# Two phases of a graph layer as one program: the second phase's setup placed inside the first phase's steps

### What is the reference?

```python
x = x + gnn(layernorm(x), adj)       # first phase
z = layernorm(x)                     # from here on: second phase
def gnn(x, adj):
    q, k, v = heads(x @ Wq + bq), heads(x @ Wk + bk), heads(x @ Wv + bv)   # 12 heads of 32
    s = where(adj > 0, q @ k.T / sqrt(32) + beta * adj, -9e15)
    return softmax(s) @ v
normed = ln(z, g1, b1)
scores = sigmoid(normed @ Wr + br)
idx = top_k(-scores, 10)             # 10 of 64 nodes of a graph
q, k, v = normed @ Wq + bq, normed @ Wk + bk, normed @ Wv + bv
attn_out = softmax(q @ k.T / sqrt(32)) @ v @ Wo + bo
pooled = sum(scores / sum(scores) * normed)
mix_out = (normed + scores * pooled) @ Wm + bm
h = z + where(in idx, attn_out, mix_out)
out = x + h + gelu(ln(h, g2, b2) @ W1 + bf1) @ W2 + bf2   # third phase
```

### Which lines change?

The two phase functions no longer open a program each. They return one function per engine; the second phase's are generators that stop at each `yield`, and the first phase's code calls `next(then)` at fixed places of its steps 9 to 15 to put the next piece of the second phase into that engine's queue. What is left of the generator follows the first phase's last step. The barrier between the two is gone, and semaphore waits on the first phase's progress stand where memory is used again; the on-chip memory is laid out by hand so that both phases fit. The pieces are: loads (steps 9, 13, 14), maxima (11, 12), all-reduce on GpSimd (13), first tokens and scales (14), bias products, row terms and weight splits (15).

In the first phase also: the mask is made in place with three dependent instructions, the low halves of step 0 are made on VectorE instead of GpSimd, and statistics and normalisation factors of steps 1 and 2 are made earlier.

Cut from the first phase (in the order of the file: sync, gpsimd, scalar, vector, tensor):

```diff
                 if ah.b < STEPS:
                     turn(ah)
+                if s.b in (9, 13, 14):
+                    next(then)
...
-                g.tensor_scalar(edge[:], adjb[:], betac[:, 0:1], None, ALU.mult)
-                g.tensor_scalar(neg[:], adjb[:], 0.0, MASKED, ALU.is_le, ALU.mult).then_inc(neg_done, 1)
-                pool.wait_ge(neg_done, s.i + 1)
-
-                reach(pool, s_evac, TILES * (s.i - 1))
-                g.tensor_tensor(mask[:, s.par], edge[:], neg[:], ALU.add).then_inc(mask_done, 1)
+                g.tensor_scalar(mask[:, s.par], adjb[:], betac[:, 0:1], None, ALU.mult).then_inc(neg_done, 1)
+                pool.wait_ge(neg_done, 2 * s.i + 1)
+                g.tensor_scalar(adjb[:], adjb[:], 0.0, MASKED, ALU.is_le, ALU.mult).then_inc(neg_done, 1)
+                pool.wait_ge(neg_done, 2 * s.i + 2)
...
                 if s.b == -1:
+                    ln(ah)
                     make_mask(nx)
...
-                if ah.b < STEPS:
+                if main and ah.b < STEPS:
                     ln(ah)
...
                     z_low(ah, 2)
                     z_low(ah, 3)
+                if s.b in (9, 13, 14, 15):
+                    next(then)
...
             ln(Step(0, 0))
-            for t in range(TILES):
-                z_low(Step(0, 0), t)
             pool.wait_ge(tops_done, NW + 1)
             g.partition_all_reduce(topa[:].rearrange("p a n -> p (a n)"), tops[:].rearrange("p a n -> p (a n)"),
                                    P, RMAX).then_inc(topall_done, 1)
+            ln(Step(0, 1))
...
                 if main:
                     exp(s, 0)
+                if s.b == STEPS - 1:
+                    next(then)
                 if proj:
                     proj_high(nx, 0)
                     proj_high(nx, 1)
                 if main:
                     pT_high(s, 0)
+                if s.b == STEPS - 1:
+                    next(then)
+                if main:
                     exp(s, 1)
+                if s.b == STEPS - 1:
+                    next(then)
                 if proj:
...
+                if s.b == STEPS - 1:
+                    next(then)
...
                 if main:
                     exp(s, 2)
+                if s.b == STEPS - 1:
+                    next(then)
                 if proj:
                     proj_high(nx, 6)
+                if s.b == STEPS - 2:
+                    next(then)
...
                 normalise(first, t)
-            for t in range(TILES):
                 z_high(first, t)
...
                     mask_scores(s, 1)
                 if tail:
                     divide(prev, 3)
+                if s.b == STEPS - 1:
+                    next(then)
...
                 if main:
                     pT_low(s, 0)
-                if norm:
+                if norm and ah.b > 1:
                     stats(ah)
+                if s.b >= STEPS - 2 and main:
+                    next(then)
                 if proj:
                     proj_low(nx, 2)
                 if main:
                     mask_scores(s, 2)
+                if s.b == STEPS - 1:
+                    next(then)
                 if proj:
                     proj_low(nx, 3)
+                if s.b in (11, 12, 14):
+                    next(then)
                 if main:
                     pT_low(s, 1)
                     divide(s, 0)
+                if s.b == STEPS - 1:
+                    next(then)
                 if proj:
                     proj_low(nx, 4)
                     proj_low(nx, 5)
+                if s.b in (11, 12, 14):
+                    next(then)
                 if main:
                     mask_scores(s, 3)
+                if s.b == STEPS - 1:
+                    next(then)
                 if proj:
                     proj_low(nx, 6)
                 if main:
                     divide(s, 1)
                 if proj:
                     proj_low(nx, 7)
+                if s.b in (11, 14):
+                    next(then)
                 if main:
                     pT_low(s, 2)
                 if proj:
                     proj_low(nx, 8)
                     proj_low(nx, 9)
+                if s.b == STEPS - 2:
+                    next(then)
+
+            def z_low(s, t):
+
+                dve.wait_ge(zh_done, TILES * s.i + t + 1)
...
+            for t in range(TILES):
+                z_low(first, t)
+            stats(Step(0, 1))
...
                 if tail:
                     pT(prev, 3)
                     pv(prev, 2)
+                if s.b == STEPS - 1:
+                    next(then)
...
                 if main:
                     pT(s, 0)
                     scores(s, 2)
+                if s.b == STEPS - 1:
+                    next(then)
...
```

From the second phase (same order):

```diff
             for n, t in enumerate((g1, b1, wr, bq, bk, bv, bo, bm)):
                 sp.dma_start(vcol[:, n, :], t.rearrange("(k p) -> p k", p=P), allow_slow_non_contiguous=True)\
                     .then_inc(vec_in, 16)
+            sp.wait_ge(gnn["wl"], 3)
             for n, w in enumerate((wq, wk, wv, wo, wm)):
                 sp.dma_start(wst[:, n], w.rearrange("(k p) n -> p k n", p=P)).then_inc(w_in[n], 16)
             sp.dma_start(cst[:], const_in).then_inc(cst_in, 16)
-            for t, r in ((b1row, b1), (wrow, wr)):
-                sp.dma_start(t[:], row(r).to_broadcast([P, D])).then_inc(row_in, 16)
             sp.dma_start(bcol_r[:], row(br).to_broadcast([P, 1])).then_inc(row_in, 16)
             for n, t in enumerate((bq, bo, bm)):
                 sp.dma_start(brow[:, n, :], row(t)).then_inc(brow_in, 16)
-            sp.dma_start(xin[:, 1], x1_v[1]).then_inc(x_in[1], 16)
+            yield
+
+            sp.wait_ge(gnn["zT"], gnn["turned"] * STEPS)
+            for t, r in ((b1row, b1), (wrow, wr)):
+                sp.dma_start(t[:], row(r).to_broadcast([P, D])).then_inc(row_in, 16)
+            sp.wait_ge(gnn["xres"], STEPS - 2)
+            sp.wait_ge(gnn["z"], TILES * (STEPS - 2))
+            load(0)
+            yield
+
+            sp.wait_ge(gnn["xres"], STEPS - 1)
+            sp.wait_ge(gnn["z"], TILES * (STEPS - 1))
+            load(1)
 
             def turn(s):
 
+                if s == 0:
...
             turn(0)
+            yield
...
-            for t in (qh, ql, qb):
+            for t in (qb, rbh, rbl, gh, gl, ch, cxh, cxl):
                 g.memset(t[:], 0.0).then_inc(zeroed, 1)
+            yield
+
+            pool.wait_ge(tops_done, NW + 1)
+            g.partition_all_reduce(topa[:], tops[:], P, RMAX).then_inc(topall_done, 1)
+            yield
+
             pool.wait_ge(const_set, 2)
             ln(0)
-            for t in (gh, gl, ch, cxh, cxl, rbh, rbl):
+            yield
+
+            pool.wait_ge(gnn["proj"], gnn["projections"] * STEPS)
+            for t in (qh, ql):
                 g.memset(t[:], 0.0).then_inc(zeroed, 1)
-            pool.wait_ge(tops_done, NW + 1)
-            g.partition_all_reduce(topa[:], tops[:], P, RMAX).then_inc(topall_done, 1)
+            yield
...
                 first_norm(0, t)
             for t in range(TILES):
                 z_high(0, t)
+            yield
+
             act.wait_ge(fold_done, 1)
             for n in ORDER:
-                if n == O:
-                    act.wait_ge(w_in[O], 16)
                 for k in range(KC):
                     s_.activation(wh[:, n, k, :], wst[:, n, k, :], ACT.Copy, scale=gs[:, n, k:k + 1]).then_inc(wh_done, 1)
+                yield
...
             tp = lambda n: topa[:, n:n + 1]
-            stats(0)
             dve.wait_ge(vec_in, 16 * NV)
             v.tensor_reduce(tops[:, NW:NW + NV], vcol[:], AX_X, ALU.max, apply_absolute_value=True).then_inc(tops_done, 1)
             for n in range(NW):
                 dve.wait_ge(w_in[n], 16)
                 v.tensor_reduce(tops[:, n:n + 1], wst[:, n].rearrange("p k n -> p (k n)"), AX_X, ALU.max,
                                 apply_absolute_value=True).then_inc(tops_done, 1)
-            for t in range(TILES):
-                z_low(0, t)
+                yield
+
+            stats(0)
+            yield
+
             dve.wait_ge(topall_done, 1)
             link(v.tensor_scalar(topa[:], topa[:], TINY, None, ALU.max))
...
             link(v.tensor_tensor(bound[:, 0:2], bz[:, 0:2], bb[:, 0:2], ALU.add))
             link(v.reciprocal(brec[:], bound[:]))
             v.tensor_scalar(cs[:, 0:3], brec[:], TOP, None, ALU.mult)
+            yield
...
             link(v.tensor_scalar(rho[:], rho[:], 1.0, 32768.0, ALU.max, ALU.min))
             link(v.tensor_scalar(rho[:].bitcast(mybir.dt.uint32), rho[:].bitcast(mybir.dt.uint32), 0x7F800000, None,
                                  ALU.bitwise_and))
+            yield
+
...
             link(v.scalar_tensor_tensor(out=sscale[:], in0=bound[:, 0:1], scalar=RSQRT_HD / (TOP * TOP),
                                         in1=bound[:, 1:2], op0=ALU.mult, op1=ALU.mult))
+
+            yield
 
...
```

(234 more changed lines are left out.)

274 lines of the change are left out of this document (118 added, 156 removed).

### Where does the old version spend its time?

One profiled execution on the slowest core, in us unless ns is written; L12 is line 12 of the kernel. 1 busy time (PEld: TensorE's weight loads), 2 busy tenths in 40 slices (PEclk: granted clock), 3 DMA queues, 4 the chain that ended last, 5 costly groups with the idle time before them and its releaser, 6 DMA issues. The chain is left out here.

```text
span 1878.6 us, 50003 instructions
## 1 busy us (share of the span) xinstructions
PE 1748.2 (93%) x21358; PEld 1053.2 (56%) x21358; DVE 1196.5 (64%) x2499; ACT 716.8 (38%) x1226; POOL 462.4 (25%) x537
## 2 busy tenths in 40 slices
PE   3899999999945999999999859999999999999998
PEld 1566666666632666666666545555555555555554
DVE  4677777777756777787877546555555555555554
ACT  3455545455413444444444214222222222222221
POOL 4678777776530110101100000000000000000000
PEclk9999999999957999999999959999999999999999
DMA  4333333332141233232331061222222222222210
GB/s 129 75 96 85 100 76 100 97 84 73 37 145 51 48 90 89 69 98 63 92 80 42 34 206 51 68 68 68 67 67 67 67 67 67 67 67 67 68 34 34
DMA packets 248551, 143.43 MB, mean 76 GB/s; under 512 B 185379, under 2 KB 247846, under 8 KB 248358
## 3 DMA queue, kind: packets, MB, share of 16 engines
q1 hardware_dynamic: 248358, 140.60, 27.0%
HBM read 65.04 MB, written 37.75 MB: 55 GB/s over the span
## 5 line engine op out<-in xcount | busy, mean ns | idle before, releaser
L896 ACT ACTIVATE mlp_act<-mlp_u_ps,mlp_u_bias,mlp_u_scale 128x512 f32<-128x512 f32 x192 | 149.2, 777 | 500.8 <-PE mlp_u_ps L1073 500.8
L975 DVE TENSOR_SCALAR mlp_act_high<-mlp_act,mlp_act_scale 128x512 f16<-128x512 f32 x192 | 93.3, 486 | 337.4 <-ACT mlp_act L896 310.3
L1090 PE MATMUL mlp_y_ps<-mlp_w_high,mlp_act_high 128*128 128x384 f16 x768 | 250.4, 326 | 1.1 <-DVE mlp_w_low L967 1.1
L1091 PE MATMUL mlp_y_ps<-mlp_w_low,mlp_act_high 128*128 128x384 f16 x768 | 250.4, 326 | 0.0
L1092 PE MATMUL mlp_y_ps<-mlp_w_high,mlp_act_low 128*128 128x384 f16 x768 | 250.4, 326 | 0.0
L1071 PE MATMUL mlp_u_ps<-mlp_zT_high,mlp_w_high 128*128 128x512 f16 x576 | 219.4, 381 | 5.6 <-DVE mlp_w_low L1048 5.6
L1072 PE MATMUL mlp_u_ps<-mlp_zT_low,mlp_w_high 128*128 128x512 f16 x576 | 219.4, 381 | 0.0
L1073 PE MATMUL mlp_u_ps<-mlp_zT_high,mlp_w_low 128*128 128x512 f16 x576 | 219.3, 381 | 0.0
L849 POOL TENSOR_SCALAR mlp_minus_mean<-mlp_mean_var 128x4 f32<-128x4 f32 x16 | 3.7, 233 | 639.6 <-DVE mlp_mean_var L940 639.6
L977 DVE SCALAR_TENSOR_TENSOR mlp_act_low<-mlp_act,mlp_act_scale,mlp_act_high 128x512 f16<-128x512 f32 x192 | 144.2, 751 | 6.9
L611 PE MATMUL gnn_proj_ps<-gnn_zT_high,gnn_w_high 128*128 128x512 f16 x288 | 112.6, 391 | 32.2 <-DVE gnn_w_low L597 26.3
(11 more groups left out here) (330 smaller groups left out, 4714.9 us busy)
## 6 DMA issues: line engine op xcount, KB each, us to landing
gnn_x_in<-in_x_dram SPq DMA_DIRECT2D x16, 768.0 KB, 4.8
x_dram<-gnn_x_out SPq DMA_DIRECT2D x16, 768.0 KB, 4.3
mix_x_in<-x_dram SPq DMA_DIRECT2D x16, 768.0 KB, 7.1
h_dram<-mix_h_out SPq DMA_DIRECT2D x16, 768.0 KB, 4.9
mlp_h_in<-h_dram SPq DMA_DIRECT2D x16, 768.0 KB, 4.7
mlp_x_in<-x_dram SPq DMA_DIRECT2D x16, 768.0 KB, 6.2
out_dram<-mlp_out SPq DMA_DIRECT2D x16, 768.0 KB, 3.6
mlp_w_staging<-in_L_ffn_W_dram SPq DMA_DIRECT2D x6, 768.0 KB, 8.3
```

The lines of the kernel that those rows point to most:

```text
L896: s_.activation(act32[:, c % 2, :], u_ps[c % BANKS][:], ACT.Gelu, bias=ubias[:, c:c + 1], scale=us[:, 0:1]).then_inc(gelu_done, 1)
L1090: mm(y, ah[:, c % RING, tk], w2h[:, c, :], start=c == 0, stop=False)
L1091: mm(y, ah[:, c % RING, tk], w2l[:, c, :], start=False, stop=False)
```

### How fast was the old version?

| What | Value |
|---|---|
| Time of the profiled execution | 1880.36 us |
| Its span | 1878.6 us |
| PE busy | 1748.2 us (93%) |
| DVE busy | 1196.5 us (64%) |
| ACT busy | 716.8 us (38%) |
| POOL busy | 462.4 us (25%) |

### What was expected?

The prediction took the joint between two phases, not TensorE, to bound the kernel where the change acts. Its sum was 1881 - 38 (joint) - 8 (start) + 6 (inserted pieces) = 1841 us, range 1825 to 1859 us.

### What happened to the run time?

The kernel needs nearly the same time, 0.46% less.

The changed kernel takes 1869.75 us (median of 5 runs, 1868.6 to 1872.59) against 1878.27 us (1877.16 to 1883.06) of the kernel before beside it: a ratio of 0.9954, 95% interval 0.9941 to 0.9967. It is faster by 8.5 us, not by the 40 us forecast.

A forecast was written before the change was run, and what follows sets the result against it.

The forecast's parts named there:

- The joint: Between the first phase's last division and the second step's statistics: of 55.8 us, 18 us stay, about 38 us go.
- The start: At the kernel's start: earlier statistics and normalisation of step 1 and an earlier all-reduce save 8 us, an estimate.
- The two waits that were to go: At the start: ScalarE's wait of 6.47 us and TensorE's of 5.87 us are one gap and go.
- The pieces in steps 9 to 14: Five maxima and first tokens in steps 11 to 14 delay, through VectorE's queue, what TensorE waits for: 6 us lost.
- The prediction's strongest way to the other side: Inserted pieces block in-order queues: last step grows 55.8 us, steps 9 to 14 lose some 12 us, about 1885 us.

### Why was the prediction wrong?

The forecast was 1841 us, 40 us less than before; measured were 1869.75, 8.5 us less. The main cause: two of the pieces, put into the queues of steps 13 and 14, stopped the first phase. With the second phase's reduction over the partitions replaced by a copy the kernel took 1854.76 us, with its first tokens put behind the last projection evictions of step 14, and their low halves into step 15, 1859.85 us, with both 1848.36 us. These two placements cost 21 us together.

- **The joint: right.** The forecast was that of 55.8 us between the first phase's last division and the second phase's next statistics, 18 us would stay as growth of the last step. From the first masked scores of step 15 to the last division 24.7 us passed before and 42.0 us after, a growth of 17.3 us, and the 55.8 us shrank to 0.5. The growth is not a backlog of the steps before it: with both placements changed it was 19.3 us (43.96 us from 510.34 to 554.30). How the 18 us divide into splits, bias products and waits was not measured.
- **The start: right in size, in part by luck.** Forecast were 8 us, and by step 0 the changed kernel is 11.1 us ahead. The new start alone, with the phases left apart, took 1868.64 us, 9.6 us less than the kernel before. The two waits that were to go only shrank, ScalarE's from 6.47 to 4.65 us and TensorE's from 5.87 to 3.46 us, as GpSimd pauses 7.02 us behind the reduction before it makes the next factors. The projection behind that wait starts 6.1 us earlier (32.89 instead of 38.98), and the reduction before it 4.3 us earlier (17.82 instead of 22.16). The other 5.0 us of the 11.1 come between this projection and the first masked scores; the forecast had no term for them.
- **The pieces in steps 9 to 14: this step failed.** Five maxima and the first tokens were priced at 6 us: "VectorE has room, but an insertion in its queue delays what TensorE waits for". The reduction in GpSimd's queue and a wait of ScalarE before the tokens had no term. Between the first masked scores of steps 10 and 15 the kernel lost 40.7 us (from 9.6 ahead to 31.1 behind): 10.1 up to step 14, where loads, memsets and maxima were put in, 14.1 at the reduction, 2.9 at the scale chain and 13.7 at the first tokens. The forecast looked at the busy shares of VectorE and TensorE. The time went in other engines' queues: GpSimd was held 13.7 us for a reduction whose busy time is 0.44 us, and ScalarE stood 7.73 us before a token piece with a projection's eviction behind it. Of the 27.8 us that the trace shows at these two, undoing both gave 21 back.
- **The sign was there to be read.** The first phase has such a reduction too, at the kernel's start; in the kernel before, its row carried 5.66 us of "issue", and was read as lateness only. The pause behind it could not be told apart there, nor in the second phase: both times GpSimd's next work also waited for VectorE's statistics (at the start these ended at 31.21 us, and GpSimd went on at 31.38). The Trainium skill (GPSIMD Engine Reference, section 3.2) gives a partition-axis `tensor_reduce` of 128 by 2048 elements 247,699 ns. No run here has that size; for 13 columns the trace shows 13.7 us of queue. The Trainium skill (GPSIMD Engine Reference, section 4) names GpSimd as the only engine for a cross-partition reduction. No run here tries another way.
- **The prediction's strongest way to the other side was half right.** It named pieces that block an in-order queue until a load, a reduction or a bias product arrives. The tokens blocked a queue in this way, though for GpSimd's factors; the reduction held its own queue by a pause. It priced steps 9 to 14 at 12 us, where 40.7 were lost up to step 15, and let the last step grow by all 55.8.
- **Why the net is 8 us.** -9.6 at step 10, +40.7 up to step 15, +17.3 in the last step and -55.3 in the joint make -6.9 us at the second phase's step 1 (the runs give -8.5). What the joint gives, 38.0 us, the steps before it take, 40.7, and about the start is left: beside each other, the new start alone and the whole change differ by 1.6 us, with overlapping intervals.

What stays open: the 10.1 us in steps 10 to 13, and the 2.9 us at the scale chain. The 10.1 belong to the pieces in the main: with all pieces behind the first phase the same stretch lost 1.9 us, with the new start alone it gained 0.6. By the masked scores, 2.9 us go between the second and third tile of step 10, behind 2.55 us of memsets on GpSimd (346.40 to 348.95). Another 4.5 us go between the third and fourth tile of step 13: there TensorE stops for 2.72 us in the middle of its score products, which the profile puts to "issue", while the second phase's transfers fill the DMA engines to 0.72 (from 460 to 464 us it is busy for 1.28 of 4 us), and goes on at a granted clock of 0.59 (464 to 468 us). Five maxima of 1.34 us each stand on VectorE between 398 and 436 us. None of these was tried by itself. In step 15 TensorE still waits 8.1 and 6.3 us for VectorE's low halves when both placements are changed.

### What carries over to other kernels?

Before work is moved into a steady step, look for each engine at what stands behind the piece in its queue and what the piece itself waits for: a piece that waits for another engine must not stand ahead of an eviction that frees a bank. Price an instruction by the gap it leaves in its queue, from the end of the one before to the start of the next, and not by its busy time. A gain at a joint is no gain while an equal wait opens in the steps in front of it; a marker that occurs in every step, such as the masked scores here, shows where it opened.

### What did the runs show of the hardware?

A reduction over the partitions on GpSimd, 13 columns wide and 0.44 us busy, held its queue for 13.7 us: 6.05 us before it and 7.21 us after. At the start of the same kernel the same pause stands behind another such reduction (7.02 us to the next instruction). Replaced by a copy, the instruction behind followed within 0.3 us of the copy's start, and the kernel was 13 us faster than the changed kernel. Why the queue pauses on both sides of the reduction, no run shows.

TensorE's granted clock was full (1.00, 2.4 GHz) from 468 to 484 us. The engine then was idle but for 0.8 us until 496 us, and the clock was 0.50 (1.2 GHz) from 488 us on. From 496 to 500 us the engine was busy all the time, still at 0.50; it had 0.83 in the next 4 us and 1.00 again from 504 us. So the idle gap of 11.2 us is followed by work at the low clock. What that adds was not measured by itself.
